# Half chunks from chunk 9 on, stores awaited by GpSimd, the flag by ScalarE, and three-term projections

**Profile.** How to read it: one execution, slowest core, us unless ns; L and a number is a source line. 1 busy time by engine, 2 the same in 40 slices (tenths; PEclk the granted TensorE clock), 3 DMA queues, 4 the chain that set the end, 5 groups by cost and what they waited for, 6 DMA issues and landing times.

```text
span 154.5 us, 3304 instructions; the slowest of 8 cores (152.4 to 154.5 us)
## 1 busy us (share of the span) xinstructions
PE 137.0 (89%) x1183; PEld 117.1 (76%) x1183; DVE 113.6 (73%) x396; ACT 114.8 (74%) x183; POOL 27.2 (18%) x52
## 2 busy tenths in 40 slices
PE   6977848947999897999999999999988999999971
PEld 6965737835888776788888888888867888788851
DVE  0549497498539389889899979895867579725794
ACT  3253569586998692998985999998887799973440
POOL 3400200500080000053000050025000600004451
PEclk9999999999999999999999999999999999999996
DMA  4999999999999999999999999999999997000033
GB/s 105 261 298 294 348 333 332 309 369 344 346 326 346 350 345 333 344 314 354 358 280 316 337 325 312 357 355 311 328 345 341 336 341 265 21 0 0 0 138 136
DMA packets 9231, 43.46 MB, mean 281 GB/s; under 512 B 1024, under 2 KB 1280, under 8 KB 6528
## 3 DMA queue, kind: packets, MB, share of 16 engines
q1 hardware_dynamic: 9216, 43.26, 83.9%
HBM read 42.21 MB, written 1.05 MB: 280 GB/s over the span
## 4 chain that ended last, share of the span: by engine, by line
DMA 39%; PE 30%; ACT 12%; DVE 9%; SPq 4%; issue 4%; POOL 1%; ACTq 0%; POOLq 0%
DMA raw<-in_adjT 39%; PE banks L827 24%; ACT mask L475 8%; PE banks L271 4%; SPq L350 2%; DVE xsum L617 2%; ACT G L455 2%; DVE G L590 2%; ACT banks L465 2%; DVE junk_dve L548 2%; SPq L369 1%; PE banks L256 1%; POOL e L422 1%; DVE xb L711 1%; DVE y L281 1%
## 5 line engine op out<-in xcount | busy, mean ns | idle before, releaser
L827 PE MATMUL banks<-G,mask 128*128 128x257 f16 x1024 | 117.9, 273 | 11.8 <-ACT mask L475 9.2
L827 PEld LDWEIGHTS banks<-G,mask 128*128 128x128 f16 x1024 | 98.3, 97 | 29.0 <-issue 10.1
L475 ACT ACTIVATE mask<-raw,step_bias 128x1024 f16<-128x1024 int32 (+1 forms) x70 | 69.5, 1043 | 16.2 <-DMA raw<-in_adjT 13.0
L422 POOL TENSOR_TENSOR e<-euler,above 128x4 f32<-128x4 f32 (+1 forms) x15 | 18.2, 1227 | 100.2 <-DVE above L575 100.2
L590 DVE SCALAR_TENSOR_TENSOR G<-x_all,e,G 128x256 f16<-128x256 f32 x64 | 26.8, 480 | 7.7 <-ACT G L455 7.7
L455 ACT ACTIVATE G<-x_all,e 128x256 f16<-128x256 f32 x64 | 27.2, 495 | 3.4 <-POOL e L422 3.3
L548 DVE CUSTOM_DVE_ANT_0 junk_dve<-x_all,wd 128x256 bf16<-128x256 f32 x60 | 21.6, 419 | 1.2 <-DMA x_all<-in_x_nodes 1.2
L598 DVE TENSOR_SCALAR banks<-banks,e 128x257 f32<-128x257 f32 x28 | 11.7, 486 | 9.8 <-PE banks L827 6.0
L617 DVE TENSOR_TENSOR xsum<-xsum,x_all 128x1024 f32<-128x1024 f32 x14 | 17.1, 1219 | 0.0
L465 ACT ACTIVATE banks<-banks,e 128x257 f32<-128x257 f32 x28 | 10.7, 439 | 1.6 <-PE banks L827 1.3
L299 POOL TENSOR_TENSOR rstd<-mv,mhalf 128x1 f32<-128x1 f32 x8 | 4.5, 559 | 21.3 <-DVE mv L290 21.0
(11 more groups left out here) (74 smaller groups left out, 61.8 us busy)
## 6 DMA issues: line engine op xcount, KB each, us to landing
raw<-in_adjT SPq DMA_DIRECT2D x21, 1024.0 KB, 17.3
raw<-in_adjT SPq DMA_DIRECT2D x22, 512.0 KB, 16.2
x_all<-in_x_nodes SPq DMA_DIRECT2D x16, 512.0 KB, 17.3
out<-y SPq DMA_DIRECT2D x1, 512.0 KB, 2.7
consts<-in_W_att SPq DMA_DIRECT2D x1, 259.5 KB, 3.0
out<-y SPq DMA_DIRECT2D x1, 256.0 KB, 2.7
out<-y SPq DMA_DIRECT2D x2, 128.0 KB, 2.0
```

The costliest lines, as they stand in the source:

```text
L422: nc.gpsimd.tensor_tensor(e[:, cols], euler[:, 0:JT + with_factor], above[:, cols], ALU.pow).then_inc(e_set, 1)
L475: nc.scalar.activation(mask[:, n % MSK, at], raw[:, n % RAW, at], ACT.Sigmoid, bias=step_bias[:, 0:1], scale=200.0).then_inc(mask_set, 1)
L827: return nc.tensor.matmul(bank(h * IT + i)[:, 0:E1], mask[:, n % MSK, at:at + P], g_slot(b)[:, t, part, 0:E1], start=(b == 0 and t == 0 an ...
```

**Starting point.**

| what | value |
|---|---|
| time, median of 3 | 156.1 us |
| the profiled execution | 156.29 us, its span 154.5 us on the slowest core (152.4 to 154.5) |
| TensorE busy | 137.0 us, 89% of the span |
| ScalarE, VectorE busy | 114.8 us, 113.6 us |
| DMA engines | busy until about 131 us, 43.46 MB in all |
| moved at 110 to 130 us | 337 GB/s |
| stores of the last two tiles | 128 KB each, 2.0 us from issue to landing |

**Reference program.**

```python
def _L0_gnn_ref(X, A, W_fc, b_fc, w_att, b_att):
    H = X @ W_fc + b_fc                      # X: 8192 x 256, W_fc: 256 x 256
    s_src, s_dst = H @ w_att[:d], H @ w_att[d:]
    scores = s_src[:, None] + s_dst[None, :] + b_att
    scores = jnp.where(A > 0, scores, -1e9)  # A: 8192 x 8192, int32, 0 or 1
    return jax.nn.softmax(scores, axis=1) @ H

x = _layernorm(x + _L0_gnn_ref(x, adj, ...), axis=-1)
```

**Modification.** Chunks 9 to 20 are also loaded in two halves (before: only 21 to 31), and the last block of nodes is queued behind the first half of chunk 26. Chunk 18 gets a small first mask part. At chunk 30 the first mask part is made before the banks are rescaled, at chunk 31 before the transposed sums of tile 1 are copied. The first four projections are done as three products of float32r terms (high x high, high x low, low x high), for which W and ZT are split. The stores are awaited by GpSimd inside the block and not by SyncE after it, and ScalarE, not VectorE, raises the flag; the check of the rows goes ahead of the normalising of tile 6.

```diff
-SMALL_FIRST = (17, 19, 20, 21, 22, 26, 27, 28)
+SMALL_FIRST = (17, 18, 19, 20, 21, 22, 26, 27, 28)
-SPLIT_FROM = 21
+SPLIT_FROM = 9
+W_SPLIT_SLOT = 8
...
         def transposed(act, f, r):
             act.wait_ge(f.zt_mm, r + 1)
+            if in_terms(f, r):
+                nc.scalar.activation(ZT_hi[:, r, :], bank(r)[:, 0:D], ACT.Copy).then_inc(f.zt_set, 1)
+                return
...
+        def transposed_low(dve, r):
+            dve.wait_ge(fast.zt_set, r + 1)
+            nc.vector.tensor_tensor(ZT_lo[:, r, :], bank(r)[:, 0:D], ZT_hi[:, r, :].bitcast(F32), ALU.subtract)\
+              .then_inc(zt_lo_set, 1)
...
         def project(pe, f, r):
+            if in_terms(f, r):
+                pe.wait_ge(zt_lo_set, r + 1)
+                terms = ((ZT_hi, W_hi), (ZT_hi, W_lo), (ZT_lo, W_hi))
+                for n, (z, w) in enumerate(terms):
+                    for k in range(KD):
+                        last = nc.tensor.matmul(y_bank(r), z[:, r, k * P:(k + 1) * P], w[:, k, :],
+                                                start=(n == 0 and k == 0), stop=(n == 2 and k == KD - 1))
+                last.then_inc(f.y_mm, 1)
+                return
...
                     for q in LOADED_AT[n]:
-                        load_nodes(q)
+                        if q != NB - 1:
+                            load_nodes(q)
...
                     for piece, (first, end) in enumerate(zip(PIECES_AT[n], PIECES_AT[n][1:])):
+                        if piece and NB - 1 in LOADED_AT[n]:
+                            load_nodes(NB - 1)
...
             pool.wait_ge(flag_set, 1)
             again = pool.value_load(flag[0:1, 0:1], min_val=0, max_val=1)
+            pool.wait_ge(stored, 16 * 4)
...
+            def raise_flag():
+                act.wait_ge(held_mm, 1)
+                nc.scalar.activation(flag[:, :], bank(0)[:, 0:1], ACT.Relu, bias=all_but_one[:, 0:1]).then_inc(flag_set, 1)
...
                 if n == LAST_OPENED:
+                    to_mask(n, last=1)
                     rescale_high(SEGS - 1)
-                if n and n != LAST_GROUP:
+                    to_mask(n, first=1)
+                elif n == NCH - 1:
+                    to_mask(n, last=1)
+                    transposed(act, fast, 1)
+                    to_mask(n, first=1)
+                elif n and n != LAST_GROUP:
                     to_mask(n)
+                if n == W_SPLIT_SLOT:
+                    act.wait_ge(consts_in, 16)
+                    nc.scalar.activation(W_hi[:, :, :], Wsb, ACT.Copy).then_inc(w_hi_set, 1)
...
-            def raise_flag():
-                dve.wait_ge(held_mm, 1)
-                nc.vector.tensor_scalar(flag[:, :], bank(0)[:, 0:1], P - 0.5, None, ALU.is_ge).then_inc(flag_set, 1)
...
+            transposed_low(dve, 0)
             for r in range(IT):
+                if r + 1 < IT:
+                    transposed_low(dve, r + 1)
                 end_of(dve, fast, r)
...
+            rows_held()
             normalise_dve(dve, fast, RT - 2)
-            rows_held()
             normalise_dve(dve, fast, RT - 1)
-            raise_flag()
...
         body.close()
-        nc.sync.wait_ge(stored, 16 * 4)
```

More of the change, by code:

```diff
@@ L10 @@
 BF16 = mybir.dt.bfloat16
+F32R = mybir.dt.float32r
 I32 = mybir.dt.int32
@@ L58 @@
 LAST_OPENED = AT[(SEG_START[SEGS - 1], 1)]
-SMALL_FIRST = (17, 19, 20, 21, 22, 26, 27, 28)
+SMALL_FIRST = (17, 18, 19, 20, 21, 22, 26, 27, 28)
 PART_AT = {n: (0, 1, 2, JT) if n in SMALL_FIRST else (0, 2, JT) for n in range(1, NCH)}
 MASKS_MADE = {n: sum(len(PART_AT[m]) - 1 for m in range(1, n + 1)) for n in range(NCH)}
-SPLIT_FROM = 21
+SPLIT_FROM = 9
 PIECES_AT = {n: (0, CW) if n < SPLIT_FROM else (0, PW, CW) for n in range(NCH)}
 WARM_UP, WARM_WT, WARM_ON, WARM_LAST = 23, 4, 20, 24
+W_SPLIT_SLOT = 8
 SOURCE_SLOT, BIAS_SLOT, FOLD_SLOT, TOTAL_SLOT, GUARD_SLOT = 6, 12, 27, 29, 29
 ADD_AT = (None,) + tuple(min(q + 8, 20) for q in range(1, 11)) + (20, 22, 23, 25, 26)
-CONSTANTS = 14
+CONSTANTS = 15
 EPS = 1e-5
@@ L125, in build @@
         WT = sb("WT", [P, KD, D + 1])
+        ZT_hi, ZT_lo = sb("ZT_hi", [P, IT, D], F32R), sb("ZT_lo", [P, IT, D], F32R)
+        W_hi, W_lo = sb("W_hi", [P, KD, D], F32R), sb("W_lo", [P, KD, D], F32R)
         bias_diag = sb("bias_diag", [P, KD, P])
@@ L160, in build @@
         step_bias = sb("step_bias", [P, 1])
+        all_but_one = sb("all_but_one", [P, 1])
         banks = ctx.enter_context(nc.psum_tensor("banks", [P, 8, 512], F32))
@@ L184, in build @@
         xb_set, guard_set, checked = sem("xb_set"), sem("guard_set"), sem("checked")
+        w_hi_set, w_lo_set, zt_lo_set = sem("w_hi_set"), sem("w_lo_set"), sem("zt_lo_set")
         held_set, held_mm, flag_set, stored = sem("held_set"), sem("held_mm"), sem("flag_set"), sem("stored")
@@ L249, in build, with in_terms @@
         gen_diag = Zf[:, :, :].rearrange("p t c -> p (t c)")[:, 0:HW]
+        def in_terms(f, r):
+            return f is fast and r < IT
         def transpose_sums(pe, f, r):
@@ L399, in _ @@
             nc.gpsimd.memset(euler[:, :], EULER).then_inc(const_set, 1)
+            nc.gpsimd.memset(all_but_one[:, :], 1.0 - P).then_inc(const_set, 1)
             nc.gpsimd.memset(mhalf[:, :], -0.5).then_inc(const_set, 1)
@@ L504, in _ @@
                     high(OPENED[n + 1])
-            for r in range(1, IT):
+            for r in range(2, IT):
                 transposed(act, fast, r)
@@ L516, in _ @@
             normalise_act(act, fast, IT + 1)
+            raise_flag()
             act.wait_ge(flag_set, 1)
@@ L706, in _ @@
                     source_score(n - SOURCE_SLOT)
+                if n == W_SPLIT_SLOT:
+                    dve.wait_ge(w_hi_set, 1)
+                    nc.vector.tensor_tensor(W_lo[:, :, :], Wsb, W_hi[:, :, :].bitcast(F32), ALU.subtract).then_inc(w_lo_set, 1)
                 if n == BIAS_SLOT:
@@ L886, in between_steps @@
                     transpose_sums(pe, fast, r)
+                if step == min(PROJECTED_AT):
+                    pe.wait_ge(w_lo_set, 1)
                 for r in PROJECTED_AT.get(step, ()):
```

**Estimate beforehand.** TensorE, nearly gapless from 118 us, was taken to set the end. Gains of 0.4 + 0.2 + 0.9 = 1.5 us off 156.1, less a little for new waits, gave 154.8 us, between 153.8 and 156.2.

**Outcome.** Run time went up by 0.85%.

The changed kernel took 157.35 us (median of 4 runs, 156.85 to 157.43) against 155.82 us for the kernel before on the same chip: ratio 1.0085, 95% interval 1.0046 to 1.0124. By the ratio it is slower by 1.3 us (the two medians lie 1.5 us apart), where 1.3 us less was forecast.

A forecast was written before the change was run, and what follows sets the result against it.

The forecast's parts named there:

- halving chunks 9 to 20: Loads of chunks 9 to 20: smaller chunks should give nothing, since bytes and rate stay and the last waits lie later.
- the wait ahead of chunk 25: TensorE's wait for a mask at 113.74 us, 0.61 us long, was expected to stay as it was.
- the tail: After the last normalised tile at 152.36 us: earlier flag gains at most 0.2 us, later joint end may cancel it; counted zero.
- strongest way to the other side: Three-term passes at the old 0.22 us and a joint end adding 0.3 us give 157.4 us; slower overall had chance 0.09.
- slow three-term pass: In the projections: a pass stays at 0.22 us, twelve take 2.6 us, 0.9 us more for each pair.
- The projections: First four tiles: twelve three-term passes at 0.11 us take 1.3 us instead of 1.74 us per pair; 0.9 us off altogether.
- Chunk 30: Making the mask ahead of the rescaling removes the 0.23 us before the products at 133.76 us; counted as 0.2 us.
- Chunk 26: First half lands about 1.5 us earlier, second half unchanged and binding soon after; 0.4 of the 0.53 us wait gained.
- The sum forecast for these parts: Chunk 26 at 0.4 us, chunk 30 at 0.2 us and projections at 0.9 us: 1.5 us off.

**Why the prediction was wrong.**

The forecast was 154.8 us, 1.3 us less; measured were 1.3 us more (1.0085, interval 1.0046 to 1.0124). Two of its steps failed, both of them parts that it counted as nothing, and each is worth 1.2 to 1.4 us.

**The main cause: halving chunks 9 to 20.** The prediction said that this gives nothing, since the bytes and their rate stay. The bytes do, the rate does not. With halves alone in the kernel before, the time rose to 1.0082 (1.0054 to 1.0110); with the halves undone in the changed kernel it fell from 1.0085 to 0.9996. The last load landed at 133.9 us instead of 132.8 us (means of the cores), and at 133.5 to 133.7 us in three further kernels with the same halves, at 132.8 to 132.9 us in the two without. With the halves cut out of the addresses that the whole chunks had in the kernel before, rows 9 KB apart, the last load landed at 134.9 us and the time was 1.0218: the cut alone slows the stream, and laying the halves end to end, as the change does, takes part of that back.

Where the loads fall behind is less plain. Between 47 and 98 us, where one kernel loads 8 KB rows of whole chunks and the other 4 KB rows of halves, a DMA engine moves 20.7 bytes per ns of its packets' time with the halves and 20.9 to 21.1 without, yet the 8 KB packets by themselves move no more than 20.5 to 20.8. At 98 us the changed kernel is 0.14 MB behind the kernel before (31.11 of 31.25 MB landed, means), at 120 us 0.49 MB (38.21 of 38.70 MB). So most of the lag arises after 98 us, where both load equal pieces, and where a 4 KB packet took 200 ns instead of 193 ns. The Trainium skill, page "DMA: Bandwidth & Descriptors", section "Bandwidth", advises to "Batch DMAs to ≥1 MiB for ≥75% of peak"; its rule is from loads of one core, and with all 8 cores loading the traces agree in the direction, 512 KB transfers being the slower ones here.

The prediction read the profile rightly in one point, that the last waits of TensorE are those for the loads of chunks 25 and 26, and then did not ask whether smaller pieces move those landings. It kept the wait ahead of chunk 25 as it was; chunk 25 started 0.4 us later, chunk 27 1.4 us later. The link is tight: chunk 27 starts 3.10 us behind the landing of chunk 26's second half on all 8 cores of the changed kernel, and 3.10 to 3.62 us behind it on the cores of the seven other kernels traced. What the halves were good for was real and worthless: TensorE ran 1.1 us ahead at chunks 14 to 21 and lost all of it in waits before chunk 25.

**The second cause: the wait for the stores on GpSimd.** The prediction counted the tail as zero: the store lands at about the end of the span anyway, and an earlier flag and a later joint end of the engines cancel. With the wait given back to SyncE, the changed kernel fell from 1.0085 to 1.0001; in the kernel with whole chunks the wait made 0.9921 into 0.9996, which is 1.2 us. Of that 0.46 us is in the span: it ends 0.49 to 0.50 us after the last store landed, on all 8 cores, and 0.03 to 0.04 us after it with SyncE waiting behind the block. Awaited inside the block, the landing comes ahead of the joint end of the engines; before, that joint end was over while the store was still under way on 6 of the 8 cores. Another 0.45 us lies behind the last profiled instruction: time less span is 1.86 to 1.90 us with the wait on GpSimd and 1.38 to 1.47 us without. Its cause is not shown, nor is that of the last 0.3 us of the 1.2 us, which is within what these intervals leave open. The wait moved both to another engine and to another place; no run has SyncE wait inside the block or GpSimd behind it, so for the part outside the span the two stand unseparated. The Trainium skill, page "Runtime: NRT & Kernel Launch", section "The ~15µs preamble/postamble breakdown", lists a barrier for all engines behind the kernel; no run here shows what it does. The prediction's strongest way to the other side had 0.3 us for this, beside a slow three-term pass that did not occur. That it named 157.4 us and 157.35 us were measured is chance. Its own terms give 157.8 us besides: 154.8, the 0.9 that is then not gained, twice 0.9 more, and 0.3.

**The projections: right, somewhat too large.** A pass was put at 0.11 us and measured 0.12 us; a pair took 1.42 us instead of 1.74 us. That is 0.64 us for the four tiles where 0.9 us stood in the sum; unrounded, its own terms give 0.84 us.

**Chunk 30: right in kind, too small.** 0.23 us was expected from making the mask ahead of the rescaling; chunk 29's start to chunk 30's is 0.39 us shorter (3.95 to 3.57 us, means). It is 3.57 us in all five kernels with the new order and 3.91 to 3.95 us in the three without; no run changes this order alone.

**Chunk 26: wrong.** 0.4 us was expected from queueing the last node block behind the first half. The second half binds, and with smaller pieces it landed 1.5 us later, where the prediction had it land when it did. Little was to be had in any case: before, chunk 27 started 3.26 us behind that landing (mean), and it started less than 3.10 us behind it on no core of any trace. With the order put back the time was 1.0086 against 1.0085, so the order is worth nothing that these runs can show.

**The rest of the change** (projections, orders, flag), with halves and wait both undone, gave 0.9921 (0.9896 to 0.9945), 1.2 us off. The sum forecast for these parts was 1.5 us. So the gains were there, and the two parts that were counted as zero took back twice as much.

Open: whether it is the number of transfers or the length of their rows that slows the stream, and why it stays slower after 98 us, where the pieces are equal. Not tried was whole chunks with 4 KB rows, which would tell those two apart.

**What to carry to other kernels.**

Where the last wait of the busiest engine is for a load, a change upstream that leaves the bytes alone still has to be priced as a change of the stream: here a finer cut filled early gaps and moved the last landing. It may pay to cut finely only the pieces that are waited for last; here chunks 21 to 31 were always halved, and no run shows what that is worth. Await the last store behind the engines' joint end, as the kernel before did, and compare both the distance from last landing to the span's end and time less span.

**What the runs showed of the hardware.**

- The stream depends on how the same bytes lie and are cut, per core with all 8 loading: last load at 132.8 us with 1 MB transfers of 8 KB rows, 9 KB apart, for chunks 9 to 20, 133.6 us with 512 KB transfers of 4 KB rows end to end, 134.9 us with the same 4 KB rows 9 KB apart. Times were 1, 1.0082 and 1.0218.
- Packets of equal size were slower later on, in a stretch where both kinds of kernel load equal pieces: 198 to 200 ns against 192 to 193 ns for 4 KB from 98 us on, in four kernels with end-to-end halves and three with whole chunks. In the kernel with rows apart it was 195 ns.
- A float32r pass of 256 columns starts every 0.12 us where a float32 one takes 0.22 us and needs two for each product; three products of float32r terms (six passes a tile) so cost 0.71 us against 0.87 us.
- Where a store is awaited, and by which engine, cost as much outside the profiled span (0.45 us) as inside it (0.46 us).
